# Linear attention plus tree FFN on eight cores: the layer-norm work for the next tiles is issued earlier in each iteration of the K/V pass

## Chip, cores and metric

The kernel runs on all 8 cores of one Trainium2 chip. Each core takes two of the 16 sequences, works alone and writes its own part of the output. The metric is device time in microseconds (us) of the slowest core.

## What is computed

`x` is 16 x 2048 x 1024 in float32. The reference, cut to what matters:

```
xn  = layernorm(x)                       # no affine part
q, k, v = xn@Wq.T+bq, xn@Wk.T+bk, xn@Wv.T+bv    # 16 heads of 64
q, k = fmap(q), fmap(k)                  # x+1 where x>0, else exp(x)
kv   = einsum('bhnd,bhnm->bhdm', k, v)   # sum over the 2048 tokens
ksum = k.sum(axis=2)
att  = (q@kv) / max(q.ksum, 1e-6)        # per head
ffn  = (silu(xn@W_in.T+b_in) * tree_path_mask) @ W_out.T
out  = x + att@Wo.T + bo + ffn           # 8 trees of depth 7, 255 nodes
```

Since `kv` and `ksum` need every token of a sequence, there is a first pass over all tiles for K and V, and a second one for the rest.

## The kernel before, in words

A core's 4096 tokens are 32 tiles of 128 tokens (`NT = 32`, 16 per sequence). The program is written out by hand, engine by engine. `em.wait(e, ...)` puts a semaphore wait ahead of the next instruction of engine `e` (T is TensorE, V is VectorE, S is ScalarE, Y is SyncE, G is GpSimd), `em.sig` lets an instruction announce that it is done, and each engine executes its instructions strictly in the order in which the Python code emits them. No scheduler reorders anything. Where the code stands in the loop body is therefore its place in the queue of each engine.

The **first pass** is the loop over `t` from line 338 on. One iteration does this:

- **K**: 16 matmuls of 128x512 (L346, two groups of 8, one for each half of the 1024 columns) from the transposed tile `s_xnt`. They wait for the ScalarE copy that made this `s_xnt`, and for two PSUM banks of the three in `BNK` to be free. VectorE then adds the bias into `s_scr1` (L351, L355).
- **kv** of the tile before (`emit_kv`): 16 small matmuls into `p_kv` (L311) and two that sum `phi(k)` (L319, L321). They wait for `s_phik` and `s_v` of that tile. After the last tile of a sequence VectorE copies `p_kv` and `p_ksb` out (L328, L329, L332); for the first sequence that falls into iteration 16.
- **xnt** (`emit_xnt`, L267 and L273): TensorE transposes the normalized tile `s_xn` of tile t+1 in 8 pieces, ScalarE copies the result to `s_xnt`.
- **V**: 8 matmuls (L370) into the third bank, and 8 (L376) into the bank that the first half of K had.
- ScalarE makes exp(min(k,0)) with a Relu (L385) and an Exp (L388) over `s_scr`.
- VectorE adds the V bias (L392, L396), which also frees the two banks, and joins phi(k) (L402).
- **sums** (`emit_sums`) of tile t+3: a ScalarE Square with an accumulated sum (L214, which leaves an accumulator read behind it) and a VectorE sum (L219).
- **pair** (`emit_pair`) and **normalize** (`emit_xnstt`) for tiles t+2 and t+3, only where t is even: three VectorE instructions on 2 columns (L232, L235, L238), a ScalarE Sqrt (L243), a VectorE reciprocal (L248), and two instructions over 1024 columns that write `s_xn` of both tiles (L255).

Bank use rotates: in iteration t the K halves go to banks `t % 3` and `(t+1) % 3`, and V to `(t+2) % 3` and `t % 3`. The K matmuls of iteration t+1 thus use bank `(t+2) % 3`, which holds the first half of V of iteration t until L392 has read it.

```
r0, r1, r2 = t % 3, (t + 1) % 3, (t + 2) % 3
em.wait("T", ev_xnTe, ev_wk, war_bank[r0], war_bank[r1])
...
em.wait("V", ev_vh[0], war_v[buf])
i = V.tensor_tensor(s_v[buf][:, 0:512], BNK[r2], s_bv_b[:, 0:512],
                    ALU.add)
war_bank[r2] = em.sig(i, "sv")
```

`s_x` has 4 buffers, `s_xn` and `s_xnt` have 2. The load of tile t+4 is issued on SyncE at the end of the body and waits for the L255 that read its buffer.

The **second pass** (Q, attention output, FFN, final addition) follows the first and shares only its buffers with it.

Of the kernel before, what the change touches and what calls it, by code (L numbers as in the profile page):

```python
# [18 lines left out]
NT = TPB * NB  # L19
# [53 lines left out]
def build_nc():  # L73
# [136 lines left out]
    def emit_sums(t, ev_x):  # L210
        p = t % 2
        xb = t % 4
        em.wait("S", ev_x, em.war.get(("sq",)), war_lnp[0])
        i = S.activation(s_phiq, s_x[xb], AF.Square,  # L214
                         accum_out=s_lnp[:, 2 + p:3 + p])
        ev_ss = em.sig(i, "ss")
        em.war[("sq",)] = ev_ss
        em.wait("V", ev_x)
        i = V.reduce_sum(s_lnp[:, p:p + 1], s_x[xb], axis=AX.X)  # L219
        ev_sv = em.sig(i, "sv")  # L220
        return (ev_sv, ev_ss)

    def emit_pair(u, se0, se1):
        pstep = s_stats.ap[0][0]
        mean_ap = bass.AP(tensor=s_stats.tensor,
                          offset=s_stats.offset + 2 * u,
                          ap=[[pstep, 128], [2, 2]])
        rstd_ap = bass.AP(tensor=s_stats.tensor,
                          offset=s_stats.offset + 2 * u + 1,
                          ap=[[pstep, 128], [2, 2]])  # L230
        em.wait("V", se0[0], se0[1], se1[0], se1[1])
        i = V.tensor_scalar(mean_ap, s_lnp[:, 0:2], 1.0 / D, None, ALU.mult)  # L232
        e = em.sig(i, "sv")
        em.wait("V", e)
        i = V.tensor_tensor(s_lnp[:, 4:6], s_lnp[:, 0:2], mean_ap, ALU.mult)  # L235
        e = em.sig(i, "sv")
        em.wait("V", e, em.war.get(("lnp68",)))
        i = V.tensor_tensor(s_lnp[:, 6:8], s_lnp[:, 2:4], s_lnp[:, 4:6],  # L238
                            ALU.subtract)
        e3 = em.sig(i, "sv")  # L240
        war_lnp[0] = e3
        em.wait("S", e3, ev_cns)
        i = S.activation(s_lnp[:, 8:10], s_lnp[:, 6:8], AF.Sqrt,  # L243
                         scale=s_cns[:, 0:1], bias=s_cns[:, 1:2])
        e4 = em.sig(i, "ss")
        em.war[("lnp68",)] = e4
        em.wait("V", e4)
        i = V.reciprocal(rstd_ap, s_lnp[:, 8:10])  # L248
        return em.sig(i, "sv")

    def emit_xnstt(u, ev_y):
        xb = u % 4
        buf = u % 2
        em.wait("V", ev_y, war_xn[buf])
        i = V.tensor_scalar(s_xn[buf], s_x[xb],  # L255
                            s_stats[:, 2 * u:2 * u + 1],
                            s_stats[:, 2 * u + 1:2 * u + 2],
                            ALU.subtract, ALU.mult)
        ev = em.sig(i, "sv")
        war_x[xb] = ev  # L260
        return ev
# [22 lines left out]
    ev_xl = [None] * NT  # L284
    sums_ev = [None] * NT
    ev_stt = [None] * NT
# [4 lines left out]
    ev_y = emit_pair(0, sums_ev[0], sums_ev[1])  # L291
# [8 lines left out]
    def emit_kv(pend):  # L300
        tt, pbuf, ev_pk, ev_pv = pend
        bb = tt // TPB
        firstt = (tt % TPB) == 0
        lastt = (tt % TPB) == TPB - 1
        em.wait("T", ev_pk, ev_pv)
        if firstt and bb == 1:
            em.wait("T", kv_evac[0], ksb_evac[0])
        for h in range(NH):
            a = h % 2
            j = h // 2  # L310
            i = T.matmul(p_kv[64 * a:64 * a + 64,  # L311
                              512 * a + 64 * j:512 * a + 64 * (j + 1)],
                         s_phik[pbuf][:, 64 * h:64 * h + 64],
                         s_v[pbuf][:, 64 * h:64 * h + 64],
                         start=(firstt and h < 2), stop=(lastt and h >= NH - 2),
                         tile_position=(0, 64 * a))
        ev_kvv = em.sig(i, "st")
        em.wait("T", ev_allone)
        T.matmul(p_ksb[:, 0:512], s_allone, s_phik[pbuf][:, 0:512],  # L319
                 start=firstt, stop=lastt)  # L320
        i = T.matmul(p_ksb[:, 512:1024], s_allone, s_phik[pbuf][:, 512:1024],  # L321
                     start=firstt, stop=lastt)
        ev_ksbb = em.sig(i, "st")
        war_phik[pbuf] = ev_ksbb
        war_v[pbuf] = ev_kvv
        if lastt:
            em.wait("V", ev_kvv)
            V.tensor_copy(s_kvb[bb][0:64, 0:512], p_kv[0:64, 0:512])  # L328
            i = V.tensor_copy(s_kvb[bb][64:128, 0:512], p_kv[64:128, 512:1024])  # L329
            kv_evac[bb] = em.sig(i, "sv")  # L330
            em.wait("V", ev_ksbb)
            i = V.tensor_copy(s_ksb[bb], p_ksb)  # L332
            ksb_evac[bb] = em.sig(i, "sv")
# [4 lines left out]
    for t in range(NT):  # L338
        buf = t % 2
        r0, r1, r2 = t % 3, (t + 1) % 3, (t + 2) % 3  # L340

        em.wait("T", ev_xnTe, ev_wk, war_bank[r0], war_bank[r1])
        ev_kh = []
        for half, bk in ((0, BNK[r0]), (1, BNK[r1])):
            for c in range(8):
                i = T.matmul(bk, s_xnt[buf][:, 128 * c:128 * (c + 1)],  # L346
                             s_wkv[:, 1024 * c + 512 * half:1024 * c + 512 * (half + 1)],
                             start=(c == 0), stop=(c == 7))
            ev_kh.append(em.sig(i, "st"))
        em.wait("V", ev_kh[0], ev_biasb, em.war.get(("scr1",)))  # L350
        i = V.tensor_tensor(s_scr1[:, 0:512], BNK[r0], s_bk_b[:, 0:512], ALU.add)  # L351
        ev_kb0 = em.sig(i, "sv")
        war_bank[r0] = ev_kb0
        em.wait("V", ev_kh[1])
        i = V.tensor_tensor(s_scr1[:, 512:1024], BNK[r1], s_bk_b[:, 512:1024],  # L355
                            ALU.add)
        ev_kb1 = em.sig(i, "sv")
        war_bank[r1] = ev_kb1

        if pending_kv is not None:  # L360
            emit_kv(pending_kv)
            pending_kv = None

        if t + 1 < NT:
            ev_xnTe_next, _ = emit_xnt(t + 1, ev_stt[t + 1], war_pxnt, p_xnt)
            war_pxnt = ev_xnTe_next

        em.wait("T", ev_wv, war_bank[r2])
        for c in range(8):
            i = T.matmul(BNK[r2], s_xnt[buf][:, 128 * c:128 * (c + 1)],  # L370
                         s_wkv[:, 8192 + 1024 * c:8192 + 1024 * c + 512],
                         start=(c == 0), stop=(c == 7))
        ev_vh0 = em.sig(i, "st")
        em.wait("T", war_bank[r0])
        for c in range(8):
            i = T.matmul(BNK[r0], s_xnt[buf][:, 128 * c:128 * (c + 1)],  # L376
                         s_wkv[:, 8192 + 1024 * c + 512:8192 + 1024 * (c + 1)],
                         start=(c == 0), stop=(c == 7))
        ev_vh1 = em.sig(i, "st")
        ev_vh = [ev_vh0, ev_vh1]  # L380
        war_xnt[buf] = ev_vh1
        ev_last_kvmm = ev_vh1

        em.wait("S", ev_kb1, em.war.get(("scr2",)))
        i = S.activation(s_scr2, s_scr1, AF.Relu, scale=-1.0)  # L385
        ev_e1 = em.sig(i, "ss")
        em.wait("S", ev_e1)
        i = S.activation(s_scr2, s_scr2, AF.Exp, scale=-1.0)  # L388
        ev_e2 = em.sig(i, "ss")
# [5 lines that stand above are left out]
        em.wait("V", ev_vh[1])  # L395
        i = V.tensor_tensor(s_v[buf][:, 512:1024], BNK[r0], s_bv_b[:, 512:1024],  # L396
                            ALU.add)
        ev_vb = em.sig(i, "sv")
        war_bank[r0] = ev_vb

        em.wait("V", ev_e2, war_phik[buf])
        i = V.scalar_tensor_tensor(s_phik[buf], s_scr1, 0.0, s_scr2,  # L402
                                   ALU.max, ALU.add)
        ev_phik = em.sig(i, "sv")
        em.war[("scr1",)] = ev_phik
        em.war[("scr2",)] = ev_phik
        pending_kv = (t, buf, ev_phik, ev_vb)

        if t + 3 < NT:
            sums_ev[t + 3] = emit_sums(t + 3, ev_xl[t + 3])  # L410
            if t % 2 == 0:
                ev_y = emit_pair(t + 2, sums_ev[t + 2], sums_ev[t + 3])
                ev_stt[t + 2] = emit_xnstt(t + 2, ev_y)
                ev_stt[t + 3] = emit_xnstt(t + 3, ev_y)

        if t + 1 < NT:
            ev_xnTe = ev_xnTe_next
        if t + 4 < NT:
            ev_xl[t + 4] = emit_xload(t + 4)
# [415 lines left out]
```

How the kernel before makes its waits and increments, by code:

```python
    def wait(self, e, *evs):  # L57
        for ev in evs:
            if ev is None:
                continue
            s, v = ev
            if v <= self.seen[e][s]:
                continue
            self.eng[e].wait_ge(self.sems[s], v)
            self.seen[e][s] = v
# [1 line left out]
    def sig(self, inst, s, k=1):  # L67
        self.cnt[s] += k
        inst.then_inc(self.sems[s], k)
        return (s, self.cnt[s])
```

## Time and profile before

| what | us |
|---|---|
| median of 2 runs | 1289.5 |
| those runs | 1278.82, 1300.18 |
| the profiled execution | 1278.59 |
| span of its slowest core (core 5) | 1277.5 |
| spans of the eight cores | 1269.6 to 1277.5 |
| TensorE busy in that span | 1129.2 (88%) |
| VectorE busy | 681.9 (53%) |
| ScalarE busy | 471.6 (37%) |

The profile is one execution with a record for each instruction. Its span runs from the first to the last instruction of a core; 1.1 us of the execution's time lie outside it. The first pass ends near 375 us in the span, and the second takes the rest. PE is TensorE's matmuls, PEld its weight loads, DVE is VectorE, ACT is ScalarE. The granted clock is a share of full speed: 1.00 is the 2.4 GHz level and 0.50 the 1.2 GHz level.

### The profile page before, as it was taken

How to read it: one execution, taken by the hardware profiler on the slowest of the kernel's cores; microseconds unless marked ns; L12 is line 12 of the kernel's file. 1: busy time of each engine (PE TensorE's matmuls, PEld its weight loads, DVE VectorE, ACT ScalarE, POOL GpSimd, SP SyncE). 2: the span in 40 equal slices, each digit the busy share in tenths (PEclk: the TensorE clock that was granted, in tenths of full speed). 3: DMA queues.
4: the chain of work that ended last, by engine and by line, in shares of the span. 5: the costliest groups of instructions: out<-in, count | busy, mean ns of one | idle time of the engine just before them, and what ended most of it. 6: DMA issues, size and time to landing. Idle time of an engine off the chain costs nothing.

```text
span 1277.5 us, 17466 instructions; the slowest of 8 cores (1269.6 to 1277.5 us)
## 1 busy us (share of the span) xinstructions
PE 1129.2 (88%) x6602; PEld 528.2 (41%) x6602; DVE 681.9 (53%) x1166; ACT 471.6 (37%) x592; POOL 8.5 (1%) x15
## 2 busy tenths in 40 slices
PE   2789898989878999999999999999998999998996
PEld 0344343434333444444444444444444444444443
DVE  3455556555544554555555456555456455466453
ACT  1355554555532422323332323432323332323431
POOL 2000000000000000000000000000000000000000
PEclk9898998898988999999999999999999999999998
DMA  9992021211026111101111200111211111111100
GB/s 176 189 188 75 33 67 34 67 35 65 34 51 97 34 33 55 46 34 34 34 34 34 66 34 33 34 33 34 66 34 34 34 34 40 59 34 34 34 17 33
DMA packets 21601, 68.27 MB, mean 53 GB/s; under 512 B 2071, under 2 KB 2071, under 8 KB 21520
## 3 DMA queue, kind: packets, MB, share of 16 engines
q1 hardware_dynamic: 14112, 50.40, 12.1%
q0 software_dynamic: 7408, 16.76, 8.4%
q8 instruction: 54, 0.88, 0.3%
q14 instruction: 27, 0.22, 0.1%
HBM read 67.13 MB, written 16.78 MB: 66 GB/s over the span
## 4 chain that ended last, share of the span: by engine, by line
PE 54%; DVE 17%; DMA 13%; issue 10%; ACT 5%; SPq 1%; DVEq 0%; POOL 0%; ACTq 0%; POOLq 0%
PE p_acc L756 17%; DMA s_x<-x 10%; PE p_acc L727 5%; PE p_acc L729 4%; PE p_kq L370 4%; PE p_kq L376 3%; PE p_tr L711 3%; DVE s_acts L513 3%; DMA s_wkv<-wvt 3%; PE p_kq L346 3%; PE p_v L370 2%; DVE s_norm L552 2%; PE p_L L479 2%; DVE s_qp L569 2%; DVE s_out L768 2%
## 5 line engine op out<-in xcount | busy, mean ns | idle before, releaser
L479 PE MATMUL p_L<-s_win,s_xnt 128*128 128x510 bf16 x1024 | 233.3, 380 | 14.6 <-DVE s_acts L513 14.0
L756 PE MATMUL p_acc<-s_wkv,s_mT 128*128 128x512 bf16 (+1 forms) x1024 | 226.5, 379 | 0.0
L492 ACT ACTIVATE s_acts<-p_L 128x1020 bf16<-128x1020 f32 x64 | 66.4, 1038 | 289.3 <-PE p_L L484 289.3
L479 PEld LDWEIGHTS p_L<-s_win,s_xnt 128*128 128x128 bf16 x1024 | 97.8, 97 | 144.6 <-issue 30.6
L756 PEld LDWEIGHTS p_acc<-s_wkv,s_mT 128*128 128x128 bf16 (+1 forms) x1024 | 98.9, 98 | 113.9
L677 ACT COPY s_qpt<-p_tr 128x512 bf16<-128x512 bf16 x32 | 18.8, 586 | 265.5 <-PE p_tr L667 265.5
L201 DVE TENSOR_SCALAR s_xn<-s_x,s_stats 128x1024 bf16<-128x1024 f32 x32 | 25.9, 812 | 146.7 <-DMA s_x<-x 146.7
L460 PE MATMUL p_acc<-s_wq,s_xnt 128*128 128x512 bf16 x256 | 99.5, 389 | 3.0 <-ACT s_xnt L273 3.0
L727 PE MATMUL p_acc<-s_wo,s_ap 128*128 128x512 bf16 x256 | 101.0, 395 | 0.0
L729 PE MATMUL p_acc<-s_wo,s_ap 128*128 128x512 bf16 x256 | 99.5, 389 | 0.0
L462 PE MATMUL p_acc<-s_wq,s_xnt 128*128 128x512 bf16 x256 | 99.1, 387 | 0.0
L513 DVE SCALAR_TENSOR_TENSOR s_acts<-s_acts,p_L 128x1020 bf16<-128x1020 bf16 x64 | 77.4, 1210 | 16.0 <-ACT s_acts L492 16.0
L346 PE MATMUL p_kq<-s_wkv,s_xnt 128*128 128x512 bf16 x344 | 81.0, 384 | 1.4 <-ACT s_xnt L273 1.4
L502 DVE TENSOR_SCALAR s_dn<-s_acts 128x1020 bf16<-128x1020 bf16 x32 | 13.7, 427 | 118.9 <-ACT s_acts L492 118.9
L597 DVE TENSOR_TENSOR s_masked<-s_masked,s_dn 128x32 bf16<-128x32 bf16 (+2 forms) x192 | 64.1, 334 | 20.7 <-DVE s_masked L597 0.9
L273 ACT COPY s_xnt<-p_xnt 128x1024 bf16<-128x1024 bf16 x32 | 32.4, 1012 | 106.1 <-PE p_xnt L267 106.1
L768 DVE TENSOR_TENSOR s_out<-p_acc,s_x 128x512 f32<-128x512 f32 x32 | 22.1, 692 | 81.8 <-PE p_acc L756 81.8
L267 PE MATMUL p_xnt<-s_ident,s_xn 128*128 128x128 bf16 x256 | 23.8, 248 | 46.9 <-DVE s_xn L255 46.9
L370 PE MATMUL p_kq<-s_wkv,s_xnt 128*128 128x512 bf16 x168 | 52.0, 466 | 0.0
L346 PEld LDWEIGHTS p_kq<-s_wkv,s_xnt 128*128 128x128 bf16 x344 | 33.9, 99 | 43.2 <-issue 3.7
L376 PE MATMUL p_kq<-s_wkv,s_xnt 128*128 128x512 bf16 x176 | 43.8, 394 | 0.0
L460 PEld LDWEIGHTS p_acc<-s_wq,s_xnt 128*128 128x128 bf16 x256 | 25.4, 99 | 43.9 <-issue 18.6
(119 smaller groups left out, 1486.8 us busy)
## 6 DMA issues: line engine op xcount, KB each, us to landing
s_x<-x SPq DMA_DIRECT2D x64, 512.0 KB, 4.4
y<-s_out SPq DMA_DIRECT2D x32, 512.0 KB, 2.9
s_win<-wint POOLq DMA_DIRECT2D x1, 4080.0 KB, 91.7
s_wkv<-woutt POOLq DMA_DIRECT2D x1, 3840.0 KB, 28.3
s_wkv<-wkt POOLq DMA_DIRECT2D x1, 2048.0 KB, 21.0
s_wkv<-wvt POOLq DMA_DIRECT2D x1, 2048.0 KB, 36.8
s_wq<-wqt POOLq DMA_DIRECT2D x1, 2048.0 KB, 48.0
s_wo<-wot POOLq DMA_DIRECT2D x1, 2048.0 KB, 63.9
```

The source lines that it names most:

```text
L346: i = T.matmul(bk, s_xnt[buf][:, 128 * c:128 * (c + 1)], s_wkv[:, 1024 * c + 512 * half:1024 * c + 512 * (half + 1)], start=(c == 0), stop ...
L370: i = T.matmul(BNK[r2], s_xnt[buf][:, 128 * c:128 * (c + 1)], s_wkv[:, 8192 + 1024 * c:8192 + 1024 * c + 512], start=(c == 0), stop=(c == 7))
L376: i = T.matmul(BNK[r0], s_xnt[buf][:, 128 * c:128 * (c + 1)], s_wkv[:, 8192 + 1024 * c + 512:8192 + 1024 * (c + 1)], start=(c == 0), stop= ...
L460: T.matmul(acc[:, 0:512], lhs, s_wq[:, 1024 * c:1024 * c + 512], start=(c == 0), stop=(c == 7))
L462: i = T.matmul(acc[:, 512:1024], lhs, s_wq[:, 1024 * c + 512:1024 * (c + 1)], start=(c == 0), stop=(c == 7))
L479: T.matmul(p_L[:, 512 * k4:512 * k4 + 510], lhs, s_win[:, WIDTH * c + 510 * kk:WIDTH * c + 510 * (kk + 1)], start=(c == 0), stop=False)
L492: i = S.activation(s_acts[pb][:, 1020 * phase:1020 * (phase + 1)].rearrange("p (b c) -> p b c", b=2), srcL, AF.Tanh, scale=0.5)
L513: i = V.scalar_tensor_tensor(sl, sl, 1.0, srcL, ALU.add, ALU.mult)
L597: i = V.tensor_tensor(bass.AP(tensor=s_masked.tensor, offset=s_masked.offset + o2, ap=[[pstep, 128], [sdd, 2], [1, sdd]]), bass.AP(tensor= ...
L727: T.matmul(acc[:, 0:512], lhs, s_wo[:, 1024 * c:1024 * c + 512], start=(c == 0), stop=False)
L729: i = T.matmul(acc[:, 512:1024], lhs, s_wo[:, 1024 * c + 512:1024 * (c + 1)], start=(c == 0), stop=False)
L756: i = T.matmul(acc[:, 512 * half:512 * (half + 1)], lhs, s_wkv[0:kj, 1024 * j + 512 * half: 1024 * j + 512 * (half + 1)], start=False, sto ...
```

## The change

The block of sums, pair and normalize is lifted from the end of the loop body to the place between `emit_xnt` and the V matmuls. Nothing is added or removed.

```diff
@@ -365,6 +365,13 @@
             ev_xnTe_next, _ = emit_xnt(t + 1, ev_stt[t + 1], war_pxnt, p_xnt)
             war_pxnt = ev_xnTe_next
 
+        if t + 3 < NT:
+            sums_ev[t + 3] = emit_sums(t + 3, ev_xl[t + 3])
+            if t % 2 == 0:
+                ev_y = emit_pair(t + 2, sums_ev[t + 2], sums_ev[t + 3])
+                ev_stt[t + 2] = emit_xnstt(t + 2, ev_y)
+                ev_stt[t + 3] = emit_xnstt(t + 3, ev_y)
+
         em.wait("T", ev_wv, war_bank[r2])
         for c in range(8):
             i = T.matmul(BNK[r2], s_xnt[buf][:, 128 * c:128 * (c + 1)],
@@ -405,13 +412,6 @@
         em.war[("scr1",)] = ev_phik
         em.war[("scr2",)] = ev_phik
         pending_kv = (t, buf, ev_phik, ev_vb)
-
-        if t + 3 < NT:
-            sums_ev[t + 3] = emit_sums(t + 3, ev_xl[t + 3])
-            if t % 2 == 0:
-                ev_y = emit_pair(t + 2, sums_ev[t + 2], sums_ev[t + 3])
-                ev_stt[t + 2] = emit_xnstt(t + 2, ev_y)
-                ev_stt[t + 3] = emit_xnstt(t + 3, ev_y)
```

TensorE's and SyncE's queues keep their order. Lines behind the new place move down by 7: the V matmuls are L377 and L383, the V bias L399 and L403, Relu and Exp L392 and L395, phi(k) L409.

VectorE in iteration t = 2, before (K bias, V bias, phi(k), then the layer-norm rows on `s_lnp`, `s_stats` and `s_xn`):

```order
L351 TENSOR_TENSOR s_scr<-p_v,s_bk_b 128x512
L355 TENSOR_TENSOR s_scr<-p_kq,s_bk_b 128x512
L392 TENSOR_TENSOR s_v<-p_kq,s_bv_b 128x512
L396 TENSOR_TENSOR s_v<-p_v,s_bv_b 128x512
L402 SCALAR_TENSOR_TENSOR s_phik<-s_scr 128x1024
L219 TENSOR_REDUCE s_lnp<-s_x 128x1
L232 TENSOR_SCALAR s_stats<-s_lnp 128x2
L235 TENSOR_TENSOR s_lnp<-s_lnp,s_stats 128x2
L238 TENSOR_TENSOR s_lnp<-s_lnp 128x2
L248 RECIPROCAL s_stats<-s_lnp 128x2
L255 TENSOR_SCALAR s_xn<-s_x,s_stats 128x1024 x2
```

And VectorE in the same iteration now:

```order
L351 TENSOR_TENSOR s_scr<-p_v,s_bk_b 128x512
L355 TENSOR_TENSOR s_scr<-p_kq,s_bk_b 128x512
L219 TENSOR_REDUCE s_lnp<-s_x 128x1
L232 TENSOR_SCALAR s_stats<-s_lnp 128x2
L235 TENSOR_TENSOR s_lnp<-s_lnp,s_stats 128x2
L238 TENSOR_TENSOR s_lnp<-s_lnp 128x2
L248 RECIPROCAL s_stats<-s_lnp 128x2
L255 TENSOR_SCALAR s_xn<-s_x,s_stats 128x1024 x2
L399 TENSOR_TENSOR s_v<-p_kq,s_bv_b 128x512
L403 TENSOR_TENSOR s_v<-p_v,s_bv_b 128x512
L409 SCALAR_TENSOR_TENSOR s_phik<-s_scr 128x1024
```

The eight layer-norm instructions moved ahead of the two V bias additions and phi(k). In odd iterations only the one sum L219 moves.

ScalarE in iteration t = 2, before (copy to `s_xnt`, Relu, Exp, Square, Sqrt):

```order
L273 COPY s_xnt<-p_xnt 128x1024
L385 ACTIVATE s_scr<-s_scr 128x1024
L388 ACTIVATE s_scr<-s_scr 128x1024
L214 ACTIVATE s_phiq,s_lnp<-s_x 128x1024
L243 ACTIVATE s_lnp<-s_lnp,s_cns 128x2
```

And ScalarE in the same iteration now:

```order
L273 COPY s_xnt<-p_xnt 128x1024
L214 ACTIVATE s_phiq,s_lnp<-s_x 128x1024
L243 ACTIVATE s_lnp<-s_lnp,s_cns 128x2
L392 ACTIVATE s_scr<-s_scr 128x1024
L395 ACTIVATE s_scr<-s_scr 128x1024
```

Square and Sqrt moved ahead of Relu and Exp; both still stand behind the copy. On TensorE the second half of V and the K matmuls behind it (here with the semaphores that they wait for: `ss` is ScalarE's, `sv` is VectorE's) stand as they stood:

```order
L377 MATMUL p_kq<-s_wkv,s_xnt 128x512 x8
L383 MATMUL p_v<-s_wkv,s_xnt 128x512 [waits sv]
L383 MATMUL p_v<-s_wkv,s_xnt 128x512 x7
L346 MATMUL p_kq<-s_wkv,s_xnt 128x512 [waits ss,sv]
L346 MATMUL p_kq<-s_wkv,s_xnt 128x512 x15
```

The last pair of rows is K of iteration 3: it waits on `sv` for the count of the V bias addition L399, which stands further back on VectorE than before.

## Rows read from the trace of the kernel before

**Rows 1.** Windows, first pass: us, busy us (count) of each engine, PE clock, DMA
```profile
47.00:372.00 325.00, 284.39 (x1793) 132.29 (x1790) 183.55 (x277) 166.82 (x193) 0.00 (x0) 0.91 0.29 70
```

**Rows 2.** Waits, 70 to 372 us: who waited for whom, total us, times, longest
```profile
PE p_xnt L267 <- DVE s_xn L255: 37.5, 14, 2.9
```

**Rows 3.** Timeline of PE, iterations 6 and 7: start, us, line, [idle before]
```profile
105.34 0.44 PE L311 MATMUL p_kv<-s_v,s_phik 128*64 128x64 bf16 x16
...
106.15 0.61 PE L267 MATMUL p_xnt<-s_ident,s_xn 128*128 128x128 bf16 x8
106.60 1.89 PE L370 MATMUL p_v<-s_wkv,s_xnt 128*128 128x512 bf16 x8
...
110.05 1.89 PE L346 MATMUL p_kq<-s_wkv,s_xnt 128*128 128x512 bf16 x8
...
113.60 0.44 PE L311 MATMUL p_kv<-s_v,s_phik 128*64 128x64 bf16 x16
...
117.25 0.61 PE L267 MATMUL p_xnt<-s_ident,s_xn 128*128 128x128 bf16 x8 [2.67 <-DVE s_xn L255]
117.69 3.29 PE L370 MATMUL p_kq<-s_wkv,s_xnt 128*128 128x512 bf16 x8
...
126.38 0.44 PE L311 MATMUL p_kv<-s_v,s_phik 128*64 128x64 bf16 x16
```

**Rows 4.** Timeline of DVE, the same two iterations
```profile
108.60 0.69 DVE L392 TENSOR_TENSOR s_v<-p_v,s_bv_b 128x512 bf16<-128x512 f32 x1 [2.39 <-PE p_v L370]
...
112.06 1.21 DVE L219 TENSOR_REDUCE s_lnp<-s_x 128x1 f32<-128x1024 f32 x1
113.45 0.17 DVE L232 TENSOR_SCALAR s_stats<-s_lnp 128x2 f32<-128x2 f32 x1 [0.18 <-DVE s_lnp L219]
...
116.01 0.17 DVE L248 RECIPROCAL s_stats<-s_lnp 128x2 f32<-128x2 f32 x1 [1.86 <-ACT s_lnp L243]
116.29 1.53 DVE L255 TENSOR_SCALAR s_xn<-s_x,s_stats 128x1024 bf16<-128x1024 f32 x2
117.74 0.68 DVE L351 TENSOR_TENSOR s_scr<-p_kq,s_bk_b 128x512 f32<-128x512 f32 x1
```

**Rows 5.** Timeline of ACT, the same two iterations
```profile
106.85 1.01 ACT L273 COPY s_xnt<-p_xnt 128x1024 bf16<-128x1024 bf16 x1 [5.34 <-PE p_xnt L267]
107.76 1.06 ACT L385 ACTIVATE s_scr<-s_scr 128x1024 f32<-128x1024 f32 x1
...
109.88 1.04 ACT L214 ACTIVATE s_phiq<-s_x 128x1024 f32<-128x1024 f32 x1
110.83 0.19 ACT L214 ACTIVATION_READ_ACCUMULATOR s_phiq<-s_x 128x1 f32 x1
114.23 1.28 ACT L243 ACT_TABLE_LOAD   x1 [3.21 <-DVE s_lnp L238]
```

**Rows 6.** Windows around the stall of iteration 7, columns as in rows 1
```profile
114.00:117.00 3.00, 0.58 (x6) 0.08 (x2) 1.03 (x3) 1.67 (x2) 0.00 (x0) 1.00 0.00 0
...
119.00:121.00 2.00, 2.00 (x6) 0.73 (x5) 0.02 (x1) 1.81 (x2) 0.00 (x0) 0.50 1.01 416
```

**Rows 7.** Timeline of PE: iteration 1, and the kv starts of iterations 2, 4, 30
```profile
50.87 0.44 PE L311 MATMUL p_kv<-s_v,s_phik 128*64 128x64 bf16 x16
...
54.92 0.61 PE L267 MATMUL p_xnt<-s_ident,s_xn 128*128 128x128 bf16 x8 [3.07 <-DVE s_xn L255]
...
62.36 0.44 PE L311 MATMUL p_kv<-s_v,s_phik 128*64 128x64 bf16 x16
...
83.06 0.44 PE L311 MATMUL p_kv<-s_v,s_phik 128*64 128x64 bf16 x16
...
359.38 0.44 PE L311 MATMUL p_kv<-s_v,s_phik 128*64 128x64 bf16 x16
```

**Rows 8.** Timeline of DVE, iteration 16: copies out of `p_kv` and `p_ksb`
```profile
211.96 0.67 DVE L328 CAST s_kvb<-p_kv 64x512 bf16<-64x512 f32 x1
...
213.37 1.23 DVE L332 COPY s_ksb<-p_ksb 128x1024 f32<-128x1024 f32 x1
```

## The prediction

> **What bounds the kernel now.** I read the windows by stage first, then the waits of the first pass, then the timelines of TensorE, VectorE and ScalarE over one pair of iterations. The change touches only the first pass. There TensorE is busy 284 of 325 us, VectorE 184 and ScalarE 167, and the mean granted clock is 0.91 [rows 1]. So TensorE sets the pace, but about 41 us it is idle, and part of what it is busy with runs at the low clock. The waits say where nearly all of that idle time sits: 14 times between 70 and 372 us TensorE stands in front of the transposes of the next tile because VectorE has not yet written `s_xn`, 37.5 us in all [rows 2]. The reader should see in the timeline of TensorE that this happens in every odd iteration and in no even one. Iteration 6 runs through: kv at 105.34, next kv at 113.60, 8.26 us [rows 3]. That is the undisturbed length of an iteration. In iteration 7 the transposes should start 0.81 us behind kv (106.15 less 105.34), so at 114.41, but start at 117.25: 2.84 us late. Then the V matmuls run at half speed: 3.29 us for eight instead of 1.89 [rows 3], with a granted clock of 0.50, the 1.2 GHz level, while it was 1.00 through the idle stretch before [rows 6]. The next kv stands at 126.38. The pair took 21.04 us instead of 2 x 8.26 = 16.52.
>
> Over the 14 pairs from iteration 2 to iteration 30 the mean is (359.38 - 62.36) / 14 = 21.22 us [rows 7]. Of the 4.70 us over 16.52, 2.84 are the stall and the other 1.86 are what the low clock costs after it. The clock's part varies: the pair from 62.36 to 83.06 took 20.70, so 1.34 for the clock, the one from 83.06 to 105.34 took 22.28, so 2.92 [rows 3, 7].
>
> **What the move takes away.** With the block lifted, `s_xn` of tiles t+2 and t+3 is written in the middle of even iteration t, and the transposes of iteration t+1 come some 6 us later. This stall of 2.84 goes.
>
> **What it puts in its place.** On VectorE the block now stands ahead of the V bias addition (L392 before, L399 now). That addition frees the PSUM bank into which the second half of K of the next iteration goes, and all K matmuls wait for it. In the trace of before it runs beside the second half of V (it ends at 109.29, K starts at 110.05 [rows 3, 4]), with 0.8 us to spare. Now it must wait for the whole layer-norm chain, and the chain can't start early, because Square stands on ScalarE behind the copy to `s_xnt`, which itself waits for the transposes. I set kv of even iteration t at 0 and build the chain, every step from a distance between rows of iterations 6 and 7:
>
> - Copy to `s_xnt` starts at 1.51 (106.85 less 105.34) [rows 3, 5].
> - Square follows where Relu stood, 0.91 later: 2.42. Its accumulator read starts 0.95 after Square and takes 0.19: done at 3.56 [rows 5].
> - VectorE's sum (1.21) is done before that, in its shadow. L232 starts at about 3.65, where the 0.09 is an estimate of the semaphore's way (L232 in the old order started 0.18 behind its releaser [rows 4]).
> - From L232 to the reciprocal, through the table load and the Sqrt, 2.56 us (116.01 less 113.45): 6.21. The two L255 start 0.28 later: 6.49. The next VectorE instruction starts 1.45 behind them (117.74 less 116.29): 7.94 [rows 4].
> - The V bias addition takes 0.69: 8.63 [rows 4]. TensorE reacts some 0.15 later (117.25 is 0.96 behind the start of the two L255, of which the first lasts about 0.8): K starts at 8.78.
>
> Undisturbed, K starts at 4.71 (110.05 less 105.34) [rows 3]. The new stall is 4.07 us, in front of K of every odd iteration. Queued behind the waiting K matmuls are kv, the transposes, V: everything. Nobody else's work is in the way after that: Relu and Exp end near 9.5 us (Sqrt out at 6.1, Relu, the second table load, Exp, from the durations in [rows 5]), phi(k) ends near 11, and kv of this tile is due only after K, near 13.9. In the odd iteration only the sum L219 is moved, and VectorE has 2.39 us idle before its V bias [rows 4], more than the 1.21 of the sum. SyncE's order is unchanged and its loads are issued earlier or at the same point, so no transfer is late.
>
> The stall thus changes by 4.07 - 2.84 = +1.23 us per pair.
>
> **The clock behind the stall.** No row shows the clock behind a stall at this place. The nearest rows are the stalls of before. There the long 512-column matmuls of K end near 113.60 and those of V begin at 117.69, 4.09 us, with only two such matmuls and small ones between; the new hole is 4.07 us with nothing in it. Since these are so alike, I take the same cost, 1.86, and for the bounds the lightest and the heaviest pair of before, 1.34 and 2.92. It cannot well vanish: a hole with 2.67 us of idle was enough each time.
>
> **Two pairs are different.** At t = 0 V waits for its weights anyway, and the chain has ended before they come, so the stall of iteration 1 goes and none replaces it. It is 54.92 - (50.87 + 0.81) = 3.24 us [rows 7], with no low clock behind it that would go too. At t = 16 the copies out of `p_kv` and `p_ksb` now stand between the K bias and the sum: K bias done at about 1.0, the two casts 1.41, the copy 1.23, the sum 1.21 and its 0.18 give L232 at 5.0 rather than 3.65 [rows 4, 8]. Part may overlap; I take 1.2 once, between 0 and 1.4.
>
> **The sum.** 14 x 1.23 = 17.2, plus 1.2, less 3.2, is +15.2 us. Made against the profiled execution of 1278.6 us, that gives **1293.8 us**, slower by 1.2%. The execution profiled lies at the lower of the two runs shown; their median of 1289.5 is the mean of 1278.8 and 1300.2. I predict the time of an execution like the profiled one. With the clock's bounds the sum runs from 15.2 - 14 x 0.52 = +7.9 (1286.5) to 15.2 + 14 x 1.06 = +30.0 (1308.6).
>
> The page "ScalarE: Activation LUTs" of the Trainium skill, section "What ACT_TABLE_LOAD costs", speaks against the change: a switch to another table set costs the 1.28 us load and a drain of about 1.38 us. Now both the load before Sqrt and its drain would stand in the chain that K waits for. The trace doesn't show the drain: the load is recorded with 1.28 us [rows 5], 0.08 behind its releaser, and VectorE's whole idle time for load and Sqrt together was 1.86 us [rows 4], which leaves no room for 1.38 more. ScalarE had been idle for 3.21 us there, though, and in the new order only for about 0.9. By the page's price the stall would be 5.45 and the sum +34.5, 1313 us; by the row it stays at +15.2.
>
> **The rivals.**
>
> *The stall just goes* (4%). If K of the odd iteration did not really have to wait for the V bias, all 4.70 us per pair would be won: 14 x 4.70 + 3.24 = 69 us, 1210 us. For it speaks that VectorE is busy only 56% of the pass, and that a chain off TensorE's path should cost nothing. Against it: the K matmuls carry a wait on VectorE's semaphore, and they share a bank with the first half of V.
>
> *The new stall is there but not longer than the old one* (18%). If the chain is shorter than I make it by a microsecond (Square can start earlier, or the pair's additions overlap more), or the clock costs only 1.3 us behind a hole that is followed by K, the sum is between -5 and +6: near 1279 us. For it speaks that the two stalls differ by only 1.23 us, against it that each step is a measured distance.
>
> *The low clock lasts through all of K* (10%). Place: the 16 K matmuls behind the stall. At the low clock each takes 0.42 instead of 0.216 us (3.29 against 1.89 us for a group in which most but not all were slow [rows 3]), so 16 cost 3.3 us instead of 1.86. Then per pair it is 1.23 + 1.44 = 2.67, and the sum is 37.4 - 2.0 = +35, 1314 us, slower by 2.8%. It passes 2% where the clock costs 2.6 us or more on average. The heaviest pair of before had 2.92, but the mean was 1.86. The drain of the paragraph above would end in the same place.
>
> **How the numbers follow.** The forecast (a new stall of about 4 us, a similar clock) holds 68%. What a measurement of this kernel can tell from no change is about 2%, that is 26 us. Faster by more than that is the first rival alone, 0.04. Slower by more is the third rival and a little of the forecast's own upper end, 0.12. The rest, 0.84, is within 2%. The range of 1279 to 1312 us leaves out the first rival and the far end of the third.
>
> **What would show it right or wrong.** In the new profile the waits should no longer list the transposes L267 waiting for L255, but K (L346) waiting for VectorE's V bias (L399), 14 times, near 4 us each. The pair should take 16.5 + 4.1 + 1.9 = 22.4 us. Iteration 1 should have no stall. The low clock should lie on L346 and no longer on the V matmuls. ScalarE should still load two tables per pair. Wrong would be a pair without any stall, a stall before K under 3 us, or more than one stall in a pair (kv waiting for phi(k)). The second pass should be unchanged, moved as a whole.

## The result, and the profile of the changed kernel

| what | before | changed |
|---|---|---|
| median of all runs, us | 1284.2 (10 runs) | 1298.8 (11 runs) |
| lowest run, us | 1278.8 | 1294.0 |
| profiled execution, slowest core's span, us | 1277.5 (core 5) | 1297.7 (core 7) |
| last kv of the first pass, mean of 8 cores, us | 371.4 | 386.2 |
| from there to the end, mean of 8 cores, us | 901.9 | 904.8 |
| one pair of iterations, t = 2 to 30, mean of 8 cores, us | 20.95 | 22.28 |

The ratio of the changed kernel to the one before is 1.0135, with a 95% interval from 1.0097 to 1.0173. It is taken from undisturbed executions alone, the medians from all. The change costs 1.35%, less than the 2% at which a difference of this kernel was to count. The lower three rows are read from the start times of the kv matmuls (L311) in each core's timeline.

First the waits between 70 and 390 us, where [rows 2] stood before; columns: who waited for whom, total us, times, longest.

```profile
PE p_kq L346 <- DVE s_v L399: 31.4, 8, 3.9
...
PE p_v L346 <- DVE s_v L399: 20.7, 5, 5.0
...
ACT L243 <- DVE s_lnp L238: 12.5, 13, 1.9
```

The wait of the transposes for `s_xn` is gone from the list. K waits for the first V bias addition instead, 13 times in this stretch and once just ahead of it, 3.92 us each but one (at t = 16, near 5.0). The third row is ScalarE's own wait ahead of the table load, about 0.9 us each time. (`p_kq` and `p_v` are the names of the banks; it is one wait under two names.)

The timeline of TensorE over iterations 6 and 7, as in [rows 3]:

```profile
106.09 0.44 PE L311 MATMUL p_kv<-s_v,s_phik 128*64 128x64 bf16 x16
...
107.35 1.89 PE L377 MATMUL p_v<-s_wkv,s_xnt 128*128 128x512 bf16 x8
109.08 1.89 PE L383 MATMUL p_kq<-s_wkv,s_xnt 128*128 128x512 bf16 x8
114.89 3.29 PE L346 MATMUL p_kq<-s_wkv,s_xnt 128*128 128x512 bf16 x8 [3.92 <-DVE s_v L399]
118.02 1.89 PE L346 MATMUL p_v<-s_wkv,s_xnt 128*128 128x512 bf16 x8
119.84 0.44 PE L311 MATMUL p_kv<-s_v,s_phik 128*64 128x64 bf16 x16
...
128.10 0.44 PE L311 MATMUL p_kv<-s_v,s_phik 128*64 128x64 bf16 x16
```

K starts 8.80 us behind kv (114.89 less 106.09). Undisturbed it would be 4.71, so it stands for 4.09 us. Its first eight matmuls then take 3.29 us instead of 1.89, as the V matmuls did in [rows 3]. From the next kv on there is no further stall: 119.84 to 128.10 is 8.26 us.

The same pair on VectorE, where [rows 4] stood:

```profile
106.87 1.21 DVE L219 TENSOR_REDUCE s_lnp<-s_x 128x1 f32<-128x1024 f32 x1
109.77 0.17 DVE L232 TENSOR_SCALAR s_stats<-s_lnp 128x2 f32<-128x2 f32 x1 [1.69 <-ACT s_phiq L214]
...
112.34 0.17 DVE L248 RECIPROCAL s_stats<-s_lnp 128x2 f32<-128x2 f32 x1 [1.86 <-ACT s_lnp L243]
112.61 1.53 DVE L255 TENSOR_SCALAR s_xn<-s_x,s_stats 128x1024 bf16<-128x1024 f32 x2
114.06 0.68 DVE L399 TENSOR_TENSOR s_v<-p_v,s_bv_b 128x512 bf16<-128x512 f32 x1
```

And on ScalarE, where [rows 5] stood:

```profile
107.61 1.01 ACT L273 COPY s_xnt<-p_xnt 128x1024 bf16<-128x1024 bf16 x1 [4.11 <-PE p_xnt L267]
108.51 1.06 ACT L214 ACTIVATE s_phiq<-s_x 128x1024 f32<-128x1024 f32 x1
109.47 0.20 ACT L214 ACTIVATION_READ_ACCUMULATOR s_phiq<-s_x 128x1 f32 x1
110.55 1.28 ACT L243 ACT_TABLE_LOAD   x1 [0.88 <-DVE s_lnp L238]
```

Read the two together as one chain: copy, Square, the three short steps, table load and Sqrt, reciprocal, two normalizations, and only then the addition that frees the bank. VectorE waits in it twice for ScalarE, 1.69 and 1.86 us, and the V bias addition, whose input has been in PSUM since about 109, starts at 114.06.

The clock around this stall, in windows; columns as in [rows 1]:

```profile
110.00:114.00 4.00, 0.97 (x5) 0.23 (x3) 1.88 (x5) 3.36 (x4) 0.00 (x0) 1.00 0.00 0
114.00:118.00 4.00, 3.11 (x8) 1.12 (x9) 2.57 (x4) 1.60 (x2) 0.00 (x0) 0.57 0.68 262
118.00:120.00 2.00, 2.00 (x19) 0.85 (x19) 0.69 (x1) 0.00 (x0) 0.00 (x0) 1.00 0.01 4
```

As in [rows 6], the granted clock is 1.00 through most of the idle stretch and low in the busy stretch that follows: 0.57 over the whole second window, and 0.50 (the 1.2 GHz level) between 115 and 117 us in windows of 1 us. It is not always so late. In the stall of iteration 3 on the same core the clock was already 0.50 between 67 and 68 us, with K starting at 68.25.

The start of the pass, where [rows 7] stood:

```profile
51.19 0.44 PE L311 MATMUL p_kv<-s_v,s_phik 128*64 128x64 bf16 x16
...
52.01 0.61 PE L267 MATMUL p_xnt<-s_ident,s_xn 128*128 128x128 bf16 x8
...
59.45 0.44 PE L311 MATMUL p_kv<-s_v,s_phik 128*64 128x64 bf16 x16
```

From this kv to the next it is 8.26 us: the stall of iteration 1 is gone.

**Where the time came from.** Over the eight cores, the 14 pairs cost 14 x (22.28 - 20.95) = +18.6 us. The iteration behind the first kv takes 8.3 instead of 12.4 us, -4.1. The first kv is 0.4 us later. That is the +14.9 us of the first pass (371.4 to 386.2). The second pass is 2.9 us longer on average, and 910.6 us on core 7, which is the slowest and so sets the time. Among the cores of this one execution it goes from 898.3 to 910.6, and in the kernels below its mean over the cores lies between 901.3 and 903.6. The other executions say that this is not the change's doing. Over ten executions of the changed kernel the mean span of the eight cores is 1289.2 us, over twelve of the kernel before, from the rounds of runs 1 to 4, 1275.1. The difference of 14.1 us is no more than what the first pass lost (the two sets come from different rounds, so a small effect could still hide in it). What lengthened the second pass on core 7 was not tried.

### The profile page after: what moved, and what is told of

Read it like the earlier page. It is cut to its first block, busy times and chain, and to the rows that moved or that the text cites. A ratio compares the mean times of both kernels' runs of the same rounds, so it can differ in the third digit from the quotient of the medians.

```text
span 1297.7 us, 17452 instructions; the slowest of 8 cores (1283.0 to 1297.7 us)
## 1 busy us (share of the span) xinstructions
PE 1126.8 (87%) x6602; PEld 524.2 (40%) x6602; DVE 687.4 (53%) x1166; ACT 468.8 (36%) x590; POOL 8.5 (1%) x15
## 4 chain that ended last, share of the span: by engine, by line
PE 53%; DVE 15%; DMA 13%; issue 10%; ACT 6%; SPq 1%; DVEq 0%; POOL 0%; ACTq 0%; POOLq 0%
PE p_acc L756 17%; DMA s_x<-x 11%; PE p_kq L346 7%; PE p_acc L727 5%; PE p_acc L729 5%; PE p_v L346 3%; PE p_tr L711 3%; DMA s_wkv<-wvt 3%; DVE s_acts L513 3%; DVE s_norm L552 2%; PE p_kq L383 2%; DVE s_qp L569 2%; DVE s_out L768 2%; DVE s_phiq L536 2%; PE p_kq L377 1%
## 5 line engine op out<-in xcount | busy, mean ns | idle before, releaser
L346 PE MATMUL p_kq<-s_wkv,s_xnt 128*128 128x512 bf16 x344 | 98.0, 443 | 36.6 <-DVE s_v L399 35.3
L727 PE MATMUL p_acc<-s_wo,s_ap 128*128 128x512 bf16 x256 | 102.7, 401 | 0.0
L729 PE MATMUL p_acc<-s_wo,s_ap 128*128 128x512 bf16 x256 | 101.0, 395 | 0.0
L346 PEld LDWEIGHTS p_kq<-s_wkv,s_xnt 128*128 128x128 bf16 x344 | 37.4, 111 | 93.8 <-issue 66.5
L346 PE MATMUL p_v<-s_wkv,s_xnt 128*128 128x512 bf16 x168 | 47.4, 433 | 20.7 <-DVE s_v L399 20.7
L469 DVE TENSOR_TENSOR p_acc<-p_acc,s_bq_b 128x1024 f32<-128x1024 f32 x32 | 39.5, 1233 | 7.6 <-PE p_acc L462 7.6
L569 DVE TENSOR_TENSOR s_qp<-s_phiq,s_norm 128x512 bf16<-128x512 f32 x64 | 41.4, 688 | 3.8 <-DVE s_norm L563 0.7
```

The source lines that it names most:

```text
L346: i = T.matmul(bk, s_xnt[buf][:, 128 * c:128 * (c + 1)], s_wkv[:, 1024 * c + 512 * half:1024 * c + 512 * (half + 1)], start=(c == 0), stop ...
L569: i = V.tensor_tensor(s_qp[:, hc:hc + 512].rearrange("p (h d) -> p h d", h=8), s_phiq[:, hc:hc + 512].rearrange("p (h d) -> p h d", h=8), ...
L727: T.matmul(acc[:, 0:512], lhs, s_wo[:, 1024 * c:1024 * c + 512], start=(c == 0), stop=False)
L729: i = T.matmul(acc[:, 512:1024], lhs, s_wo[:, 1024 * c + 512:1024 * (c + 1)], start=(c == 0), stop=False)
```

## The experiments

The theory has three parts: K waits for the V bias addition because the layer-norm chain stands ahead of it on VectorE; Sqrt ahead of Relu and Exp on ScalarE is a second, hidden delay; and each hole on TensorE costs its own length plus a stretch at the low clock. Runs 1 to 4 and 6 each take away or restore one of these, and run 5 is built from what they showed. The ratios are to the kernel before, timed on the same chip in the same rounds.

### 1. Only the sums move

Against the kernel before, with the lines on `emit_xnstt` left out:

```diff
+        if t + 3 < NT:
+            sums_ev[t + 3] = emit_sums(t + 3, ev_xl[t + 3])
+
         em.wait("T", ev_wv, war_bank[r2])
...
-        if t + 3 < NT:
-            sums_ev[t + 3] = emit_sums(t + 3, ev_xl[t + 3])
-            if t % 2 == 0:
-                ev_y = emit_pair(t + 2, sums_ev[t + 2], sums_ev[t + 3])
+        if t + 3 < NT and t % 2 == 0:
+            ev_y = emit_pair(t + 2, sums_ev[t + 2], sums_ev[t + 3])
```

> Only the sums of tile t+3 (Square on ScalarE, sum on VectorE) are moved up; pair and normalize stay at the end of the body as before. My theory: what made the change slower is that pair and normalize stand ahead of the V bias addition; the sums alone are harmless there and shorten the old chain by the VectorE sum that stood behind phi(k). Relu and Exp come 1.1 us later behind Square, so phi(k) starts at about 5.9 us behind kv instead of 5.6, and L232 at 7.1 instead of 8.1. The old stall before the transposes then is about 1.8 us instead of 2.84, a low clock follows in most pairs: per pair 1.0 us less or a little more, ratio to the kernel before 0.98 to 0.99. Rival (the extra work in front of Relu and Exp on ScalarE is what costs): kv waits for phi(k) and the ratio is 1.005 or more.

Measured: ratio 0.9682 (0.9658 to 0.9705), a gain of 3.2%, more than expected. A pair takes 18.37 us. TensorE's timeline over an odd iteration with its old stall:

```profile
105.95 0.44 PE L311 MATMUL p_kv<-s_v,s_phik 128*64 128x64 bf16 x16
...
108.39 0.61 PE L267 MATMUL p_xnt<-s_ident,s_xn 128*128 128x128 bf16 x8 [1.46 <-DVE s_xn L255]
...
110.56 1.89 PE L379 MATMUL p_kq<-s_wkv,s_xnt 128*128 128x512 bf16 x8
```

And the window over most of its first pass:

```profile
70.00:330.00 260.00, 236.19 (x1611) 113.31 (x1639) 169.21 (x253) 153.94 (x180) 0.00 (x0) 1.00 0.26 71
```

The stall shrank to 108.39 - (105.95 + 0.81) = 1.63 us, as expected to 0.2 us. What was not expected: on this core the granted clock is 1.00 throughout. On all eight cores, no stall of 1.63 us had a slow group of matmuls behind it between 70 and 326 us. Two stalls of each core are a little longer, 1.92 and 1.98 us, and behind one of these 16, the 1.92 us of core 0, stands the only slow group:

```profile
181.88 3.38 PE L373 MATMUL p_v<-s_wkv,s_xnt 128*128 128x512 bf16 x8
```

So the second half of the changed block is what hurts, while the first half alone is worth 3.2%.

### 2. The V bias addition ahead of the pair

Against the changed kernel (the body between the V matmuls and the second V bias addition; `...` marks what is left out):

```diff
         if t + 3 < NT:
             sums_ev[t + 3] = emit_sums(t + 3, ev_xl[t + 3])
-            if t % 2 == 0:
-                ev_y = emit_pair(t + 2, sums_ev[t + 2], sums_ev[t + 3])
-                ev_stt[t + 2] = emit_xnstt(t + 2, ev_y)
-                ev_stt[t + 3] = emit_xnstt(t + 3, ev_y)
...
+        em.wait("V", ev_vh[0], war_v[buf])
+        i = V.tensor_tensor(s_v[buf][:, 0:512], BNK[r2], s_bv_b[:, 0:512],
+                            ALU.add)
+        war_bank[r2] = em.sig(i, "sv")
+
+        if t + 3 < NT and t % 2 == 0:
+            ev_y = emit_pair(t + 2, sums_ev[t + 2], sums_ev[t + 3])
+            ev_stt[t + 2] = emit_xnstt(t + 2, ev_y)
+            ev_stt[t + 3] = emit_xnstt(t + 3, ev_y)
...
-        em.wait("V", ev_vh[0], war_v[buf])
-        i = V.tensor_tensor(s_v[buf][:, 0:512], BNK[r2], s_bv_b[:, 0:512],
-                            ALU.add)
-        war_bank[r2] = em.sig(i, "sv")
```

> The changed kernel, but on VectorE the first V bias addition stands ahead of pair and normalize (behind the sum). ScalarE keeps the changed order. My theory: K of the odd iteration no longer waits (the addition ends near 4.0 us behind kv, K is due at 4.7). But ScalarE still has Sqrt with its table load ahead of Relu and Exp, so phi(k) ends near 11.0 and kv, due at 8.3, waits about 2.9 us for it. Pair about 16.5 + 2.9 + 1.6 = 21.0 us, ratio to before 0.99 to 1.00. Rival A (the V bias addition is all there is to it): no stall in any pair, 16.5 us a pair, ratio 0.95. Rival B (the place of the addition isn't the cause): K still stands 4 us, ratio 1.013.

Measured: ratio 1.0005 (0.9990 to 1.0021), pair 21.20 us. TensorE's waits between 70 and 360 us now read, for the main one:

```profile
PE p_kv L311 <- DVE s_phik L411: 40.6, 14, 3.5
```

And its timeline at the place of the old and the new stall:

```profile
107.62 1.89 PE L346 MATMUL p_kq<-s_wkv,s_xnt 128*128 128x512 bf16 x8
109.35 1.89 PE L346 MATMUL p_v<-s_wkv,s_xnt 128*128 128x512 bf16 x8
114.07 0.64 PE L311 MATMUL p_kv<-s_v,s_phik 128*64 128x64 bf16 x16 [2.83 <-DVE s_phik L411]
```

K starts 4.71 us behind kv (107.62 less 102.91) as if undisturbed, so the place of the addition is the whole cause of the stall at K. But kv then starts 2.9 us late (114.07; due 3.55 us behind K, at 111.17), waiting for phi(k). VectorE in turn waits for Exp, which stands behind Sqrt and a second table load on ScalarE (L401 and L411 are Exp and phi(k) in this kernel):

```profile
110.25 1.28 ACT L401 ACT_TABLE_LOAD   x1
111.55 1.06 ACT L401 ACTIVATE s_scr<-s_scr 128x1024 f32<-128x1024 f32 x1
```

```profile
112.70 1.22 DVE L411 SCALAR_TENSOR_TENSOR s_phik<-s_scr 128x1024 bf16<-128x1024 f32 x1 [0.97 <-ACT s_scr L401]
```

Both rivals are out. The stall was not removed but moved one stage on, and the time is that of the kernel before.

### 3. K's wait split between its two banks

Against the changed kernel:

```diff
-        em.wait("T", ev_xnTe, ev_wk, war_bank[r0], war_bank[r1])
+        em.wait("T", ev_xnTe, ev_wk, war_bank[r0])
         ev_kh = []
         for half, bk in ((0, BNK[r0]), (1, BNK[r1])):
+            if half == 1:
+                em.wait("T", war_bank[r1])
```

> The changed kernel, but the wait of K for its two PSUM banks is split: the first 8 matmuls wait only for the bank of the first half (free long before), the wait on the bank that the V bias addition frees stands ahead of the second 8. My theory: the first half (1.73 us) fills a part of the hole, the stall falls from 4.09 to about 2.36 us, in front of the second half; per pair 1.7 us less with the same clock cost, and up to 1.7 more if the clock stops falling: ratio to before 0.975 to 0.995. Rival (K waits for something else than this bank, such as the copy to s_xnt): no change, ratio 1.013.

Measured: ratio 0.9884 (0.9865 to 0.9903), pair 20.34 us. TensorE's timeline:

```profile
104.57 1.89 PE L348 MATMUL p_kq<-s_wkv,s_xnt 128*128 128x512 bf16 x8
108.65 2.89 PE L348 MATMUL p_v<-s_wkv,s_xnt 128*128 128x512 bf16 x8 [2.19 <-DVE s_v L401]
```

The first half runs at once, the second waits: 108.65 is 2.35 us behind the 106.30 (104.57 + 1.73) at which it was due. So it is that bank that K waits for. The pair gained 22.28 - 20.34 = 1.94 us, 1.74 of it the hole (4.09 less 2.35) and 0.20 what follows it. The clock still falls behind 2.35 us in most pairs: eight matmuls take 2.89 us above, and the mean granted clock from 70 to 330 us is 0.92. In 21 of the 112 pairs of the eight cores it does not fall; those take 19.25 us. That is 0.38 more than 16.52 + 2.35, since kv then waits a little for phi(k), which the slow matmuls hide in the other pairs. Splitting one wait makes the changed kernel 1.2% faster than the one before, without touching the order that delays it.

### 4. The new hole filled with matmuls

Against the changed kernel:

```diff
         ev_last_kvmm = ev_vh1
+        if t % 2 == 0 and 0 < t and t + 3 < NT:
+            em.wait("T", war_bank[r1])
+            for c in range(18):
+                T.matmul(BNK[r1], s_xnt[buf][:, 128 * (c % 8):128 * (c % 8 + 1)],
+                         s_wkv[:, 1024 * (c % 8):1024 * (c % 8) + 512],
+                         start=True, stop=True)
```

> The changed kernel with 18 extra matmuls of 128x512 (3.9 us at the full clock) behind V in each even iteration with a pair from t = 2 on, into the bank that the first half of K overwrites afterwards; nobody reads them. They fill the hole of 4.09 us and end before it does. My theory: the hole stays 4.1 us long, but the clock no longer falls, and the 1.67 us per pair that it cost are gone: 14 x 1.67 = 23 us less than the changed kernel, ratio to before 0.99 to 1.00, and L346 shows no group at half speed. Rival (the slow matmuls are not due to the idle stretch): clock as in the changed kernel, ratio 1.013 or more.

Measured: ratio 0.9903 (0.9867 to 0.9939), pair 20.68 us. The timeline shows the filler and K behind it, the windows the clock:

```profile
104.26 4.05 PE L393 MATMUL p_kq<-s_wkv,s_xnt 128*128 128x512 bf16 x18
108.35 1.89 PE L346 MATMUL p_kq<-s_wkv,s_xnt 128*128 128x512 bf16 x8
```

```profile
104.00:108.00 4.00, 4.00 (x20) 1.75 (x18) 2.10 (x4) 3.90 (x4) 0.00 (x0) 1.00 0.09 7
108.00:112.00 4.00, 3.96 (x24) 1.59 (x24) 2.72 (x4) 1.06 (x1) 0.00 (x0) 1.00 0.78 256
```

K starts 4.09 us late (108.35 less 104.26) exactly as without the filler, but runs at full speed. The filler adds 252 matmuls in 14 iterations and saves 22.28 - 20.68 = 1.60 us per pair. This is the clock's share, measured by itself. The loads of `x` that happen to run in the same stretch are not what lowers the clock: the DMA engines are 78% busy in the second window above at a clock of 1.00, and were 68% busy at 0.57 in the changed kernel.

### 5. The layer-norm work spread over the even iteration

The queues of an even iteration with a pair, written anew against the kernel before; `emit_pair` is cut into its VectorE steps (`_a`), the Sqrt (`_s`) and the reciprocal (`_b`):

```diff
+        do_pair = t % 2 == 0 and t + 3 < NT
+        if do_pair:
+            sums_ev[t + 3] = emit_sums(t + 3, ev_xl[t + 3])
+
         em.wait("T", ev_wv, war_bank[r2])
...
         war_bank[r2] = em.sig(i, "sv")
+        if do_pair:
+            e3, rs = emit_pair_a(t + 2, sums_ev[t + 2], sums_ev[t + 3])
+            e4 = emit_pair_s(e3)
         em.wait("V", ev_vh[1])
...
         pending_kv = (t, buf, ev_phik, ev_vb)
 
-        if t + 3 < NT:
+        if do_pair:
+            ev_y = emit_pair_b(e4, rs)
+            ev_stt[t + 2] = emit_xnstt(t + 2, ev_y)
+            ev_stt[t + 3] = emit_xnstt(t + 3, ev_y)
+        elif t + 3 < NT:
             sums_ev[t + 3] = emit_sums(t + 3, ev_xl[t + 3])
-            if t % 2 == 0:
-                ev_y = emit_pair(t + 2, sums_ev[t + 2], sums_ev[t + 3])
-                ev_stt[t + 2] = emit_xnstt(t + 2, ev_y)
-                ev_stt[t + 3] = emit_xnstt(t + 3, ev_y)
```

> A version built from the findings so far. In even iterations: Square and the VectorE sum behind the copy to s_xnt, as in the changed kernel; then the first V bias addition; then the three short steps L232, L235, L238; then the second V bias addition and phi(k); the reciprocal and the two normalizations last. On ScalarE Relu and Exp stand ahead of Sqrt. Odd iterations as before. My theory (each engine's queue just has to offer in time what TensorE waits for next: the bank by 4.7 us, phi(k) by 8.3, s_xn by 9.1 behind kv): Sqrt starts behind Exp at 5.7, the reciprocal near 7.5, the first s_xn at 8.5; no stall over 0.3 us in any pair, no fall of the clock, 16.5 to 16.9 us per pair, last kv near 310 us, ratio to before 0.945 to 0.955. Rival (the layer-norm chain with its two table loads does not fit into two iterations at TensorE's pace): a stall of 1 us or more stays in each pair, 17.5 us or more, ratio 0.96 or more, no better than moving the sums alone.

Measured: ratio 0.945 (0.935 to 0.955), median 1219.4 us, last kv at 306.3 us. The interval is wide; the first pass alone ends 65.1 us earlier than in the kernel before (371.4), which is 5.1% of the 1277.5 us. Thirteen of the 14 pairs take 16.52 us. The window over the first pass:

```profile
47.00:305.00 258.00, 256.03 (x1791) 124.05 (x1789) 184.10 (x275) 166.10 (x193) 0.57 (x1) 1.00 0.37 88
```

TensorE is busy 256 of 258 us at the full clock. Those 13 pairs take exactly twice the undisturbed iteration. The pair of t = 16 takes 17.54 us on every core, against the expectation of no stall over 0.3 us (the mean of all 14 is 16.60): the copies out of `p_kv` and `p_ksb` and the sum stand ahead of the V bias addition there, and K starts 1.01 us late. Elsewhere the work fits. On VectorE one sees why, in iteration 8 (line numbers are this kernel's: L403 and L410 the V bias, L416 phi(k), L254 and L261 reciprocal and normalization; kv at 108.39):

```profile
111.65 0.69 DVE L403 TENSOR_TENSOR s_v<-p_kq,s_bv_b 128x512 bf16<-128x512 f32 x1 [0.83 <-PE p_kq L381]
...
114.16 1.22 DVE L416 SCALAR_TENSOR_TENSOR s_phik<-s_scr 128x1024 bf16<-128x1024 f32 x1
115.86 0.17 DVE L254 RECIPROCAL s_stats<-s_lnp 128x2 f32<-128x2 f32 x1 [0.48 <-ACT s_lnp L246]
116.13 1.54 DVE L261 TENSOR_SCALAR s_xn<-s_x,s_stats 128x1024 bf16<-128x1024 f32 x2
```

The bank is free 3.95 us behind kv (due 4.7), phi(k) done at 7.0 (due 8.3), the first `s_xn` at about 8.5 (due 9.1). The same work, the same instructions and the same two table loads per pair as in the kernel that lost 1.35%.

### 6. The old hole filled with matmuls

In the kernel before, 12 matmuls of the same kind behind kv in iterations 3, 5, ... 29:

```diff
+        if t % 2 == 1 and 1 < t and t + 1 < NT:
+            em.wait("T", war_bank[r2])
+            for c in range(12):
+                T.matmul(BNK[r2], s_xnt[buf][:, 128 * (c % 8):128 * (c % 8 + 1)],
+                         s_wkv[:, 1024 * (c % 8):1024 * (c % 8) + 512],
+                         start=True, stop=True)
         if t + 1 < NT:
             ev_xnTe_next, _ = emit_xnt(t + 1, ev_stt[t + 1], war_pxnt, p_xnt)
```

> The kernel before with 12 extra matmuls of 128x512 (2.6 us at the full clock) in the stall in front of the transposes of iterations 3 to 29, odd ones; they write to the bank that the first half of V overwrites afterwards, nobody reads them. My theory: the stall's 2.84 us stay, the clock no longer falls behind it, and the 1.59 us per pair that this cost (mean over the eight cores) are gone: pair 19.4 us, 22 us less in all, ratio 0.98 to 0.985. If the clock is not what the slow V matmuls suffer from: ratio 1.00 or more.

Measured: ratio 0.980, with a wide interval (0.955 to 1.005) that does not by itself exclude no change. The pair does: 19.37 us, the same on every core, against 20.95, and 19.35 or 19.36 in every pair but one of each core. And the window:

```profile
47.00:345.00 298.00, 291.72 (x1918) 139.32 (x1955) 184.31 (x277) 167.40 (x193) 0.00 (x0) 1.00 0.31 76
```

The clock cost of the old stall is 20.95 - 19.37 = 1.58 us per pair, in the mean.

## Why the prediction was right

The direction, the mechanism and the size came out: 1293.8 us forecast as +15.2 us, 1.2%; measured 1.35% (0.97 to 1.73%), which is 1295.9 us by the ratio, and +14.9 us in the first pass. That the sum comes within 0.3 us of those 14.9 is partly luck. The pairs cost 18.6 us (forecast 17.2 + 1.2), iteration 1 gave back 4.1 (forecast 3.2), and the first kv came 0.4 later, which was not in the sum. These errors of up to 0.9 us partly cancel.

- **The pace.** Two undisturbed iterations at 8.26 us are 16.52. Run 5 shows them as a pair: 16.52, in 13 of 14.
- **The stall removed.** The 2.84 us in front of the transposes are gone in every pair, as forecast.
- **The stall put in its place.** The chain was forecast to hold K until 8.78 us behind kv; it was 8.80. Its links by the rows of iteration 6: Square at 2.42 (forecast 2.42), L232 at 3.68 (3.65), reciprocal at 6.25 (6.21), normalizations at 6.52 (6.49), V bias at 7.97 (7.94). The stall is 4.09 us, forecast 4.07. Runs 2 and 3 show that it is this addition and this bank.
- **The clock.** The level was off. I took 1.86 us from core 5, the slowest; the mean of the eight cores is 20.95 - 16.52 - 2.84 = 1.59 before, and run 6 measures 1.58. In the changed kernel run 4 measures 1.60. So the assumption that the two holes cost alike holds, and since only the difference enters the sum, the level taken too high did no harm. Single pairs of the changed kernel vary more than my bounds downwards. They go from 20.60 us, a pair without any low clock (two on each core), to 23.56, or 2.95 us for the clock; the 24.25 us at t = 16 holds the longer stall too. The prediction's sentence that a hole with 2.67 us of idle was enough each time holds for core 5, whose rows it read, but not for the chip: in the kernel before, 9 of the 112 pairs, on six of the eight cores, took 19.35 us, the stall and nothing for the clock.
- **The two special pairs.** At t = 16 K started 225.19 - 215.35 = 9.84 us behind kv, 1.04 later than elsewhere (forecast 1.2). Iteration 1 gained 4.1 us on average, not 3.24: on four of the eight cores the clock had been low behind that stall too, which core 5 didn't show.
- **The sum.** 16.52 + 4.09 + 1.04/14 = 20.68 is run 4's pair to the hundredth. Adding the 1.60 gives 22.28 again, but that is no second proof, since the 1.60 is the difference of the two.

Of the rivals, "the stall just goes" fell with the first row of the waits. "Not longer than the old one" and "low clock through all of K" fell with the pair of 22.28 us, though single pairs come near the latter, as in iteration 3, where the 16 matmuls take 6.14 us instead of the 3.62 at the full clock:

```profile
68.25 6.14 PE L346 MATMUL p_kq<-s_wkv,s_xnt 128*128 128x512 bf16 x16 [3.92 <-DVE s_v L399]
```

Load and Sqrt together held VectorE for 1.86 us, as in [rows 4], though ScalarE had been idle for only about 0.9 us ahead of the load rather than 3.21. The drain of about 1.38 us that the Trainium skill ("ScalarE: Activation LUTs", "What ACT_TABLE_LOAD costs") adds to each switch did not appear. In run 5 the Sqrt's table load stands directly behind Exp:

```profile
113.00 1.06 ACT L399 ACTIVATE s_scr<-s_scr 128x1024 f32<-128x1024 f32 x1
114.07 1.28 ACT L246 ACT_TABLE_LOAD   x1
115.37 0.39 ACT L246 ACTIVATE s_lnp<-s_lnp,s_cns 128x2 f32<-128x2 f32 x1
```

It starts 0.01 us behind Exp's end and the Sqrt follows it at once. A switch costs 1.3 us here.

What I missed was in the other direction. Half of the block was a good move: with the sums alone the clock stays up, and I expected less of run 1 because I let the low clock follow most stalls of 1.8 us.

## What to carry to other kernels

Before moving a block earlier in an in-order queue, write down for each instruction that it overtakes who waits for it and by when; here one addition of 0.69 us had 0.8 us to spare and was put behind a chain with two waits for another engine in it. A chain that goes back and forth between engines should be cut at its waits, and the deadlines of the bottleneck engine fitted into the gaps: the same instructions gave +1.35% in one block and -5.5% (-4.5 to -6.5) interleaved. And a stall on TensorE should be priced with what the clock takes behind it, here 1.6 us in the mean on top of 2.8 or 4.1, and nothing on top of 1.6.

## What the runs showed of the hardware

- The clock's cost is not a share of the stall: in the mean 1.58 us per pair behind 2.84 us and 1.60 behind 4.09, but none behind 1.63 (granted clock 1.00 from 70 to 330 us on run 1's slowest core). Between them lie the stalls of 1.92 and 1.98 us in run 1, with slow matmuls behind one of 16, and the 2.35 us of run 3, with a fall in 91 of 112 pairs.
- Useless matmuls in a hole make a kernel faster: 252 of them (18 in each of 14 pairs) took 1.60 us off each pair in run 4, 12 per pair took 1.58 off in run 6. K started at the same 4.09 us with them as without.
- The low clock does not follow every hole. In the changed kernel's iteration 13 on core 7 a hole of the same 3.92 us is followed by K at full speed:

```profile
181.24 1.89 PE L346 MATMUL p_kq<-s_wkv,s_xnt 128*128 128x512 bf16 x8 [3.92 <-DVE s_v L399]
```
